# Two permutes of a graph kernel: one bare row one-hot on VectorE, its two multiples on ScalarE

**Trace summary.** How to read it: one execution, slowest core, us unless ns; L and a number is a source line. 1 busy time by engine, 2 the same in 40 slices (tenths; PEclk the granted TensorE clock), 3 DMA queues, 4 the chain that set the end, 5 groups by cost and what they waited for, 6 DMA issues and landing times. The chain is left out here.

```text
span 4351.5 us, 89648 instructions
## 1 busy us (share of the span) xinstructions
PE 3006.1 (69%) x23551; PEld 1855.4 (43%) x23551; DVE 3041.0 (70%) x10292; ACT 1894.8 (44%) x6834; POOL 2435.9 (56%) x2564
## 2 busy tenths in 40 slices
PE   5597876776576557997577666577766677665295
PEld 3251113333243335775344444344444444443174
DVE  5779999889737773224587777588777587777525
ACT  2000000000137771112587774487775487776322
POOL 3777757777537760000677774577774577775100
PEclk8669989999755558998555556655555655555597
DMA  2000013333311110000644443544443544443000
GB/s 90 11 2 2 2 37 106 106 105 105 72 12 10 10 9 22 22 1 28 133 109 108 108 108 65 122 109 108 108 108 78 120 108 108 108 108 74 22 1 32
DMA packets 200135, 292.95 MB, mean 67 GB/s; under 512 B 110595, under 2 KB 140254, under 8 KB 199934
## 3 DMA queue, kind: packets, MB, share of 16 engines
q0 software_dynamic: 108656, 245.98, 23.2%
q1 hardware_dynamic: 91310, 44.97, 4.3%
HBM read 270.29 MB, written 20.50 MB: 67 GB/s over the span
## 5 line engine op out<-in xcount | busy, mean ns | idle before, releaser
L831 POOL DMA_INDIRECT work<-table_att,work x1368 | 1296.4, 948 | 930.7 <-ACT work L932 513.7
L1003 PE MATMUL psum<-ident,work 128*128 128x128 f32 x1656 | 559.3, 475 | 362.1 <-ACT work L956 362.1
L1011 PE MATMUL psum<-work 128*32 128x65 f32 (+1 forms) x13248 | 418.7, 295 | 313.7 <-ACT work L963 256.5
L956 ACT ACTIVATE work<-work 128x128 f32<-128x128 f32 x1656 | 529.8, 390 | 233.7 <-DVE work L871 233.7
L1003 PEld LDWEIGHTS psum<-ident,work 128*128 128x128 f32 x1656 | 302.1, 182 | 662.7 <-ACT work L956 489.5
L507 ACT ACTIVATE work<-x,stats 128x256 f32<-128x256 f32 x100 | 49.2, 493 | 1102.4 <-DVE stats L487 1102.4
L871 DVE SCALAR_TENSOR_TENSOR work<-psum,work 128x128 f32<-128x128 f32 x1656 | 465.0, 343 | 86.1 <-ACT work L946 83.2
L437 POOL DMA_INDIRECT sorted<-xt x400 | 416.0, 1040 | 182.2 <-issue 121.3
L1011 PEld LDWEIGHTS psum<-work 128*32 128x32 f32 x13248 | 331.4, 165 | 433.6 <-DVE acc L865 371.9
L865 DVE SCALAR_TENSOR_TENSOR acc<-acc,work,psum 128x65 f32 (+1 forms) x1656 | 445.4, 269 | 80.7 <-DMA acc<-table_att 16.8
L946 ACT ACTIVATE work<-psum,work 128x128 f32<-128x128 f32 x1656 | 475.1, 375 | 53.4 <-DVE work L881 51.8
(11 more groups left out here) (306 smaller groups left out, 4264.0 us busy)
## 6 DMA issues: line engine op xcount, KB each, us to landing
work<-table_att,work POOLq DMA_INDIRECT x1368
table_att<-acc SPq DMA_DIRECT2D x75, 132.0 KB
acc<-table_att SPq DMA_DIRECT2D x12, 812.5 KB, 19.4
work<-table_sum,index POOLq DMA_INDIRECT x415, 2.7
sorted<-xt POOLq DMA_INDIRECT x400, 2.2
work<-table_gate,work POOLq DMA_INDIRECT x288, 2.4
work<-in_L_ffn_W_dram SPq DMA_DIRECT2D x8, 512.0 KB, 6.1
table_sum<-acc SPq DMA_DIRECT2D x25, 128.0 KB
```

The source lines that it names most:

```text
L831: nc.gpsimd.indirect_dma_start(out=rows[s][:, t, :], out_offset=None, in_=table[:, 0:rw], in_offset=bass.IndirectOffsetOnAxis(ap=f.index[s ...
L956: nc.scalar.activation(f.pt[s % 2][:, t, :], f.y[s % 2][:, t, :], ACT.Exp, bias=f.neg[s][:, t, 1:2]).then_inc(exped, 1)
L1003: nc.tensor.transpose(ps_p[s % 2][:, t * P:(t + 1) * P], f.pt[s % 2][:, t, :], m.ident[:, :]).then_inc(turned2, 1)
L1011: ins = nc.tensor.matmul(ps_s[s % 2][DB * h:DB * (h + 1), t, :], f.p[s % 2][:, t, DB * h:DB * (h + 1)], rows[s][:, t, h * w1:(h + 1) * w1] ...
```

**Old kernel.**

| what | value |
|---|---|
| time, median of 3 runs | 4346.48 us (4343.77 to 4349.46) |
| the profiled execution, its own time | 4353.19 us, span 4351.5 us |
| VectorE / TensorE / GpSimd / ScalarE busy | 70% / 69% / 56% / 44% of the span |
| permute of the third graph, first to last row one-hot started | 340.9 to 622.9 us |
| the 400 scatter DMAs, first and last start | 63.1 and 600.0 us; 2.2 us median to landing |
| the four merge reads, first and last issue | 598.0 and 604.8 us; 4.5 us median to landing |
| ScalarE busy, 340 to 624 us and 644 to 1145 us | 0.00 us in both |
| sum stage, 644 to 1145 us (501 us) | VectorE busy 453.70 us, GpSimd 379.10 us and 0.30 us between its gathers |

**Reference program.**

```python
# x: (3125, 256); src, dst: (50000,); a second graph of 32768 edges for the gates
x = x + segment_sum(w[:, None] * (layernorm(x) @ W)[dst], src, 3125) + bias
x = x + experts(layernorm(x), gates from a GAT over the 32768-edge graph)   # 4 experts, top 2
x = x + three GAT layers over the 50000-edge graph                          # 4 heads of 64
x = x + experts(layernorm(x), routing)                                      # 8 experts, top 2
```

**Patch.** VectorE makes one bare row one-hot (value 1) per column, in a new f16 tile `perm_raw` per slot. ScalarE reads it and writes its multiples by `high` and `low`; TensorE waits for ScalarE's semaphore `scaled`. In `permute_edges` every fifth column is left as it was; in `sum_edges` all columns go through ScalarE. The five slots grow by 64 words each in the shared work tile. The matmuls and the unpacking stay.

```diff
@@ -11,8 +11,9 @@
 NT = (N + P - 1) // P
 LAST = N - (NT - 1) * P
 F = 512
-WORK = 17200
+WORK = 17476
 PERM = 5
+ALONE = 5
 COPIES = 4
 GN = 5
 HEADS = 4
@@ -383,11 +384,21 @@
         nc.vector.tensor_copy(bucket, ps_bucket)
         chain.next(nc.vector.tensor_scalar(starts, ps_start, -BIG, None, ALU.mult))
 
+def scaled_by_act(f):
+
+    return f % ALONE != ALONE - 1
+
+
+def scaled_until(f):
+
+    return sum(1 for g in range(f + 1) if scaled_by_act(g))
+
+
 def permute_edges(nc, block, m, name, edges, nch, record, lows, rows):
 
 
     fc, ncol = columns_for(edges), nch
-    built, moved, steps = (m.sem(f"{name}_{s}") for s in ("built", "moved", "steps"))
+    built, scaled, moved, steps = (m.sem(f"{name}_{s}") for s in ("built", "scaled", "moved", "steps"))
     to_row, to_col, high, low = (record[:, k, :] for k in range(4))
     ps = [m.psum[6][:, 0:ncol], m.psum[7][:, 0:ncol]]
     col_hot = [m.perm_col[s][:, 0:ncol] for s in range(PERM)]
@@ -401,6 +412,9 @@
             if f >= PERM:
                 dve.wait_ge(moved, f - PERM + 1)
             nc.vector.tensor_scalar(col_hot[s], m.iota_wide[:, 0:ncol], to_col[:, f:f + 1], None, ALU.is_equal)
+            if scaled_by_act(f):
+                nc.vector.tensor_scalar(m.perm_raw[s], m.iota_wide[:, 0:P], to_row[:, f:f + 1], None, ALU.is_equal).then_inc(built, 1)
+                continue
             nc.vector.tensor_scalar(row_hot[s][:, 0, :], m.iota_wide[:, 0:P], to_row[:, f:f + 1], high[:, f:f + 1], ALU.is_equal, ALU.mult)
             nc.vector.tensor_scalar(row_hot[s][:, 1, :], m.iota_wide[:, 0:P], to_row[:, f:f + 1], low[:, f:f + 1],
                                     ALU.is_equal, ALU.mult).then_inc(built, 1)
@@ -412,11 +426,23 @@
         nc.vector.tensor_scalar(lows, whole, -1.0, -STEP, ALU.add, ALU.mult)
         chain.next(nc.vector.scalar_tensor_tensor(rows, part, 1024.0, ps[1], ALU.mult, ALU.add))
 
+    @block.scalar
+    def _(act):
+        for f in range(fc):
+            if scaled_by_act(f):
+                s = f % PERM
+                act.wait_ge(built, f + 1)
+                nc.scalar.activation(row_hot[s][:, 0, :], m.perm_raw[s], ACT.Copy, scale=high[:, f:f + 1])
+                nc.scalar.activation(row_hot[s][:, 1, :], m.perm_raw[s], ACT.Copy, scale=low[:, f:f + 1]).then_inc(scaled, 1)
+
     @block.tensor
     def _(pe):
         for f in range(fc):
             s = f % PERM
-            pe.wait_ge(built, f + 1)
+            if scaled_by_act(f):
+                pe.wait_ge(scaled, scaled_until(f))
+            else:
+                pe.wait_ge(built, f + 1)
             for k in range(2):
                 ins = nc.tensor.matmul(ps[k], row_hot[s][:, k, :], col_hot[s], start=f == 0, stop=f == fc - 1)
             ins.then_inc(moved, 1)
@@ -724,9 +751,7 @@
             if g >= PERM:
                 dve.wait_ge(moved, g - PERM + 1)
             nc.vector.tensor_scalar(col_hot[s], m.iota_wide[:, 0:nch], to_col[:, g:g + 1], None, ALU.is_equal)
-            nc.vector.tensor_scalar(row_hot[s][:, 0, :], m.iota_wide[:, 0:P], to_row[:, g:g + 1], high[:, g:g + 1], ALU.is_equal, ALU.mult)
-            nc.vector.tensor_scalar(row_hot[s][:, 1, :], m.iota_wide[:, 0:P], to_row[:, g:g + 1], low[:, g:g + 1],
-                                    ALU.is_equal, ALU.mult).then_inc(built, 1)
+            nc.vector.tensor_scalar(m.perm_raw[s], m.iota_wide[:, 0:P], to_row[:, g:g + 1], None, ALU.is_equal).then_inc(built, 1)
 
         def unpack():
             chain = Chain(dve, steps)
@@ -765,10 +790,18 @@
                 out=f.rows[c % RS][:, :], out_offset=None, in_=table,
                 in_offset=bass.IndirectOffsetOnAxis(ap=index[:, c:c + 1], axis=0)).then_inc(landed[c % RS], 16)
 
+    @block.scalar
+    def _(act):
+        for g in range(fc):
+            s = g % PERM
+            act.wait_ge(built, g + 1)
+            nc.scalar.activation(row_hot[s][:, 0, :], m.perm_raw[s], ACT.Copy, scale=high[:, g:g + 1])
+            nc.scalar.activation(row_hot[s][:, 1, :], m.perm_raw[s], ACT.Copy, scale=low[:, g:g + 1]).then_inc(scaled, 1)
+
     @block.tensor
     def _(pe):
         def move(g):
-            pe.wait_ge(built, g + 1)
+            pe.wait_ge(scaled, g + 1)
             for k in range(2):
                 ins = nc.tensor.matmul(ps_moved[k], row_hot[g % PERM][:, k, :], col_hot[g % PERM], start=g == 0, stop=g == fc - 1)
             ins.then_inc(moved, 1)
@@ -1507,7 +1540,7 @@
     m.pid_wide = sb("pid_wide", [P, P])
     wide = NCF
     m.iota_wide = m.work[:, 15000:15000 + wide // 2].bitcast(F16)
-    slot = wide // 2 + P
+    slot = wide // 2 + P + P // 2
     at_slot = [15000 + wide // 2 + slot * s for s in range(PERM)]
     assert at_slot[-1] + slot <= WORK
     m.prefix = m.work[:, 14700:14900].bitcast(BF16)
@@ -1516,7 +1549,8 @@
     m.squares = m.work[:, 5400:5400 + GN * D].rearrange("p (k d) -> p k d", k=GN)
     m.empty = m.work[:, 13200:13200 + 3 * NCS]
     m.perm_col = [m.work[:, b:b + wide // 2].bitcast(F16) for b in at_slot]
-    m.perm_row = [m.work[:, b + wide // 2:b + slot].bitcast(F16).rearrange("p (k n) -> p k n", k=2) for b in at_slot]
+    m.perm_raw = [m.work[:, b + wide // 2 + P:b + slot].bitcast(F16) for b in at_slot]
+    m.perm_row = [m.work[:, b + wide // 2:b + wide // 2 + P].bitcast(F16).rearrange("p (k n) -> p k n", k=2) for b in at_slot]
     m.record = space[:, 0:1200].rearrange("p (f k) -> p f k", k=3)
     m.row = space[:, 1200:1600].bitcast(I32)
     m.trips = sb("trips", [P, 3], I32)
```

More of the change, by code:

```diff
@@ L686, in sum_edges @@
 def sum_edges(nc, block, m, name, table, rec, index, bucket, bias_in, edges, nch, record, lows, sources):
-    hot, summed, taken, biased, built, moved, steps, loaded = (m.sem(f"{name}_{s}") for s in ("hot", "summed", "taken", "biased", "built", "moved", "steps", "loaded"))
+    hot, summed, taken, biased, built, scaled, moved, steps, loaded = (
+        m.sem(f"{name}_{s}") for s in ("hot", "summed", "taken", "biased", "built", "scaled", "moved", "steps", "loaded"))
     fc = columns_for(edges)
```

**Outcome.** Faster: a run takes 0.91% less time than it did.

The kernel takes 4309.74 us, the median of 8 runs (4306.69 to 4316.27), against 4350.32 us before (8 runs, 4343.77 to 4353.74): 40.6 us less, a ratio of 0.9909 with a 95% interval of 0.9898 to 0.9920. The profiled executions have spans of 4351.5 and 4308.7 us. The gain is twice the 20 us that were forecast.

A forecast was written before the change was run, and what follows sets the result against it. VectorE was taken to pace the third graph's permute, with the merge also waiting for GpSimd's scatter, and gathers to pace the sum stage. About 17 us plus 3 to 5 gave about 20 us saved: 4326 us, range 4313 to 4334.

The forecast's parts named there:

- The permute's new length: Third graph's permute: VectorE's load falls from 282 to about 212 us, ScalarE gets 190 to 210, ending between 554 and 580.
- The gate behind the permute: Merge after the third graph's permute: it also needs the scatter and its reads, so only about 17 of 60 us count.
- The scatter's own pace: GpSimd's scatter in the third graph's stage: 1.41 us each during the permute, quicker only after it, giving 3 to 5 us.
- The 3 to 5 us for the end: Gain from the last 20 to 33 scatters running at the quicker pace once the third graph's permute is over.
- a lower part for a quicker scatter: Lower part of the range, down to 4313 us: the lighter VectorE load lets the scatter run faster all along.
- The sum stage: Second graph's permute: GpSimd's gathers fill the whole stretch of 490 us, so taking 256 operations from VectorE gives nothing.

**Why the prediction had the direction right and half of the size.**

**The main cause.** The kernel gained 40.6 us because the stage with the third graph's permute ends 36.0 us earlier, and this has two parts of nearly the same size. The merge of the scattered records no longer waits for the permute, only for the scatter: 16.8 us. And GpSimd's scatter itself (400 small indirect DMAs), which runs beside the permute and now ends the stage, is quicker: its last one starts 19.2 us earlier. Beside the permute the scatter keeps step with VectorE's columns (a column is the time from one wide one-hot to the next), and the new column lets it start every 1.300 us instead of every 1.413. With the third graph's permute changed alone the kernel took 4309.1 us, the same as with the full change.

**The permute's new length: met, but partly by luck.** It was put at 0.53 us a column on VectorE with an end near 554 us, and at about 0.3 us for each operation of ScalarE. The column takes 0.520 us, the last load of weights starts at 555.1, and ScalarE's operations start 0.29 us apart. Two errors offset each other in that: a bare narrow one-hot starts the next operation after 0.16 us, where 0.22 was used, which by itself would make 0.476 us a column; and VectorE's operations are now lengthened at times by waits beside the scatter (0.48 instead of 0.24 us for some bare one-hots), which the prediction did not have and which gives most of it back.

**The gate behind the permute: right.** It was argued that only 17 of the 60 us that the permute gains lie on the path, because the merge also needs the last scatter and the reads behind it. The distance from the last scatter's start to the merge fell from 26.6 to 9.8 us, 16.8 us. That the permute's end is off the path is shown by the run in which ScalarE took every column: the permute ended 20 us later than in the full change and the time was the same, 4309.8 us.

**The scatter's own pace: the step that failed.** The prediction said that a scatter would go on at 1.41 us a step, from one start to the next, as long as the permute ran and at 1.25 to 1.26 after it, and gave this 3 to 5 us. It treated 1.41 us as the price of working beside a permute at all. Measured were 1.300 us a step during the permute and a last scatter that starts 19.2 us earlier (580.8 for 600.0). The 3 to 5 us for the end were right: 22 scatters started behind the permute, at 1.27 us a step, which is 3 us less than at 1.41. What was put at nothing is the pace beside the permute: 160 scatters at 1.300 instead of 1.413 us, 18 us. (Ahead of the permute the scatter was about 2 us later than before, which the 19.2 already contain.) Those 18 us are most of the 20 us that were missed. The range had a lower part for a quicker scatter, but it stopped at 4313 us.

**What sets the pace.** With VectorE idle, behind the permute of the new kernel, a scatter takes 0.96 us and 0.30 to the next, 1.26 us a step. Beside the permute its step is a simple ratio of VectorE's column: 2 columns of 0.707 us before, 5 columns for two scatters after (2 x 1.300 = 5 x 0.520). Before, each of the 99 scatters from 400 to 540 us started 0.14 to 0.16 us behind the start of a wide one-hot. The number of VectorE's operations and their form do not explain the step by themselves. With only one-scalar operations, all on VectorE, the column was 0.748 us and the scatter 1.496 us a step, the slowest of all. With three operations in 0.646 us, VectorE always busy and at a higher rate than before, it was 1.293 us, faster than before. With one operation more than before and a column of 0.914 us it was 1.371 us, also faster than before. In all these kernels the step is the next whole number or half of the measured column above 1.26 us: 2 x 0.707 is 0.15 above it, and every scatter pays that; 2.5 x 0.520 is 0.04 above it. That is a description of what was measured, not yet a rule to forecast with, for two reasons. The column can itself be lengthened by the scatter: with one operation more it was 0.914 us beside the scatters and 0.869 behind the last one, while before it was 0.707 us in both. And where VectorE waited for other engines, in the kernel with every column through ScalarE, the step was 2.20 columns and changed from one scatter to the next.

The Trainium skill, page SBUF — State Buffer, section "SBUF: two separate sides", describes a mechanism that could be behind this: VectorE and GpSimd share a pair of SBUF ports that one instruction locks and the other waits for, so that in VectorE's two-port modes GpSimd cannot write its descriptors. The traces agree in that both sides can wait: scatters of 1.03 and 1.17 us instead of 0.96, and VectorE operations of 0.48 instead of 0.24 us. They do not agree with a lock held for the whole of a scatter: before, five VectorE operations started within each of the 99 scatters of 1.11 us, and the column was no longer than without scatters. No run shows that these operations use the two-port modes, or which operation locks out which access of a scatter. So the step in simple ratios is shown, and its cause inside the chip is not.

**The sum stage: right.** It was forecast that nothing is gained where GpSimd's gathers set the pace. From first to last gather it is 525.3 us after and 525.6 before.

**What stays open.** 40.6 less 36.0 leaves 4.6 us. The time from the start of the merge to the end was 3724.9 us in the profile of before, 3718.1 in that of after, and 3713.3 to 3723.0 in the six other profiles, in no order that follows the changes. That is a spread between executions as large as the rest itself, and no cause is claimed for it. The scatter also ran differently ahead of the permute, where no edit reaches: its 201st start lay between 319.7 and 331.0 us in the eight profiles. So a last scatter that is some us earlier or later says little by itself; the step beside the permute, which varied by 0.01 us or less between stretches of one trace in the kernels that keep step, says more.

**What to carry to other kernels.**

When a busy engine is relieved, look for everything else that the next step waits for, and then ask what the relief does to the pace of that. A producer that shares something with the relieved engine has no fixed price for working beside it: here a scatter cost 1.26, 1.30, 1.41 or 1.50 us, by how the loop's period fitted its own. Before taking such a slowed-down time as a constant, lay the start times of the two engines beside each other and form the ratio; where it is a whole number or a half, a small change of one period, even a longer one, may move the other. Look also at the slower engine once the other has stopped: that tells which of the two has been waiting.

**What was not expected of the hardware.**

- GpSimd's indirect scatter runs in step with VectorE's loop as long as VectorE does not wait for others: step over column was 2.00, 2.50, 2.50, 2.50, 2.00, 2.00 and 1.50 in seven kernels, and 2.20 in the one where VectorE had idle time. With VectorE idle the step is 1.26 us.
- Either side can be the one that waits. Before, the scatter took 1.11 us instead of 0.96 and VectorE's column was 0.707 us with and without it; with one operation more, the column was 0.914 us beside the scatter and 0.869 without.
- More work on VectorE can make the scatter faster: 1.371 us a step with four operations a column, 1.413 with three.
- A narrow f16 one-hot of 128x128 with one scalar lets the next operation start after 0.16 us, the one with two scalars after 0.22 us. With the bare one-hot in the two-scalar form the column was 0.541 instead of 0.520 us, the scatter's step 1.352 instead of 1.300 us, and the kernel 10.9 us slower, though the permute's end was not on the path. By the traces the longer step makes about 8 us.
- The gathers of the sum stage show no such cost: 948 ns after and 949 before, beside the same kind of VectorE operations. There it was VectorE whose operations varied: the wide one-hot of 128x360 took between 0.30 and 0.53 us before. Whether the gathers are what lengthened it is not shown.
